# Attention phase on one core: each engine gets its own order of a pair's steps, and the second norm moves wholly to ScalarE

## The diff under test

Each engine gets its own order for the steps of an iteration, written as `on(i - k, step)`. The norm of the upper four tiles goes from DVE to ACT, in the same form as the lower four; it is taken at the end of the iteration in which the statistics were made, and so is the shift before it. Waits that the old order made needless are written out. The core of the diff:

```diff
 (PE)
-                    turn_x(f) score(c) turn_hn(b) embed(f) reduce_rows(b) turn_p(c) query(b)
-                    average(c, f) turn_sr(b) turn_a(c) keys_and_values(b) spread_values(b, 0)
-                    project(c) spread_values(b, 1)
+                    on(i, turn_x)
+                    on(i - 2, score)
+                    on(i - 1, turn_hn)
+                    on(i, embed)
+                    on(i - 1, reduce_rows)
+                    on(i - 2, turn_p)
+                    on(i - 2, average)
+                    on(i - 1, query)
+                    on(i - 2, turn_a)
+                    on(i - 1, turn_sr)
+                    on(i - 1, keys_and_values)
+                    on(i - 2, project)
+                    on(i - 1, spread_values, 1)
+                    on(i - 1, spread_values, 0)
 (ACT)
-                    keep_x(f) keep_hn(b) exponent(c) square_x(e) square_h(f) keep_q(b) keep_p(c)
-                    keep_a(c) keep_sr(b) keep_keys_and_values(b) keep_aT(c) guess_x(e)
-                    spread_keys(b) norm_n(f)
+                    on(i, keep_x)
+                    on(i - 2, exponent)
+                    on(i - 1, keep_hn)
+                    on(i, square_h)
+                    on(i + 1, square_x)
+                    on(i - 2, keep_p)
+                    on(i - 2, keep_a)
+                    on(i + 1, guess_x)
+                    on(i - 1, keep_q)
+                    on(i - 1, keep_sr)
+                    on(i - 2, keep_aT)
+                    on(i - 1, keep_keys_and_values)
+                    on(i - 1, spread_keys)
+                    on(i, norm_n)
 (POOL)
-                    center_x(e) add_bias(b) power("sr", b) power("h", f) add_beta(f) scale_x(e)
-                    spread_keys(b) power("n", f)
+                    on(i - 2, spread_keys)
+                    on(i - 1, add_bias)
+                    on(i + 1, center_x)
+                    on(i, power, "h", hr, hv)
+                    on(i - 1, power, "sr", sr, sv)
+                    on(i, add_beta)
+                    on(i, power, "n", nr, nv)
+                    on(i + 1, scale_x)
 (DVE)
-                    shift_n(b) norm_n(b) sum_x(e) shift_scores(c) weigh_keys(c) variance_x(e)
-                    stats_sr(b) variance_h(f) norm_sr(b) rstd_x(e) gain_h(f) mask_values(b, 0)
-                    stats_n(f) add_residual(c) mask_values(b, 1)
+                    on(i + 1, sum_x)
+                    on(i - 2, shift_scores)
+                    on(i - 2, weigh_keys)
+                    on(i, variance_h)
+                    on(i + 1, variance_x)
+                    on(i - 1, stats_sr)
+                    on(i, gain_h)
+                    on(i - 1, norm_sr)
+                    on(i, stats_n)
+                    on(i - 2, add_residual)
+                    on(i + 1, rstd_x)
+                    on(i, shift_n)
+                    on(i - 1, mask_values, 1)
+                    on(i - 1, mask_values, 0)
 (norm_n on ACT; DVE's norm_n is gone)
-                    for k in range(T):
-                        last = act.activation(hn[:, k * D:k * D + D], residual(p)[:, k * D:k * D + D], ACT.Identity,
-                                              scale=nr[:, k:k + 1], bias=nsh[:, k:k + 1])
-                    last.then_inc(s["n_normed"], 1)
+                    for l in range(2):
+                        for t in range(T):
+                            k = l * T + t
+                            last = act.activation(hn[:, k * D:k * D + D], residual(p)[:, k * D:k * D + D], ACT.Identity,
+                                                  scale=nr[:, k:k + 1], bias=nsh[:, k:k + 1])
+                        last.then_inc(s["n_normed"], 1)
```

More of the change, by code:

```diff
@@ L151, in attention_phase @@
         " x_summed x_mean x_centered x_squared x_sqsummed x_nv x_ln x_guess x_rstd x_normed x_turned xm_kept"
-        " conv_done h_squared h_sqsummed h_var h_rstd h_gained h_ready n_bn n_aggr n_var n_rstd n_moved n_normed n_normed_d h_biased"
+        " conv_done h_squared h_sqsummed h_var h_rstd h_gained h_ready n_bn n_aggr n_var n_rstd n_moved n_normed h_biased"
         " hn_turned hnT_kept sr_done sr_bn sr_aggr sr_var sr_rstd sr_normed srn_turned xs_kept kv_done kv_kept"
@@ L202, in scored, with on @@
             return bank(6).rearrange("p (g b k) -> p g b k", b=2, k=KEYS)
-        def stages(i):
-            return [p if 0 <= p < PAIR else None for p in (i + 1, i, i - 1, i - 2)]
+        def on(p, step, *more):
+            if 0 <= p < PAIR:
+                step(p, *more)
         with nc.Block() as block:
@@ L227, in turn_x @@
                     pe.wait_ge(s["x_normed"], 2 * p + 2)
+                    if p:
+                        pe.wait_ge(s["xm_kept"], 4 * p)
                     if p >= 2:
@@ L252, in turn_hn @@
                 def turn_hn(p):
-                    pe.wait_ge(s["n_normed"], p + 1)
-                    pe.wait_ge(s["n_normed_d"], p + 1)
+                    pe.wait_ge(s["n_normed"], 2 * p + 2)
                     if p:
@@ L279, in query @@
                     for l in range(2):
+                        pe.wait_ge(s["hnT_kept"], 2 * p + l + 1)
                         pe.matmul(bank(2 + l).rearrange("p (n o) -> p o n", o=4), w["wq"][:, :], half(hnT, l), start=True, stop=True)                          .then_inc(s["q_done"], 1)
@@ L300, in spread_values @@
                         pe.wait_ge(s["q_kept"], 2 * p + 2)
+                    elif p:
+                        pe.wait_ge(s["p_kept"], p)
                     for l in range(2):
@@ L307, in score @@
                 def score(p):
+                    pe.wait_ge(s["q_kept"], 2 * p + 2)
                     pe.wait_ge(s["k_spread_a"], 2 * p + 2)
@@ L324, in turn_p, with average @@
                     mm.then_inc(s["p_turned"], 1)
-                def average(p, f):
+                def average(p):
+                    pe.wait_ge(s["v_lo_spread"], 2 * p + 2)
                     pe.wait_ge(s["p_kept"], p + 1)
-                    if f is not None:
-                        pe.wait_ge(s["xm_kept"], 4 * (f + 1))
+                    pe.wait_ge(s["xm_kept"], 4 * min(p + 3, PAIR))
                     for l in range(2):
@@ L360, in _ @@
                 mm.then_inc(s["pe_summed"], 1)
[L361 to L389, removed]
+                for i in range(0, PAIR + 2):
+                    on(i, turn_x)
[12 more added lines that the diff above has]
+                    on(i - 1, spread_values, 0)
             @block.scalar
@@ L437, in keep_hn @@
                             act.wait_ge(s["q_done"], 2 * p)
+                            act.wait_ge(s["sr_done"], 2 * p)
                         act.activation(half(hnT, l), bank(2 + l), ACT.Identity, bias=w["n1_b"][:, 0:1],
@@ L458, in keep_keys_and_values @@
                         act.wait_ge(s["k_spread_a"], 2 * p)
+                        act.wait_ge(s["v_lo_done"], 2 * p)
                         act.wait_ge(s["v_hi_done"], 2 * p)
@@ L539, in scale_x, with power @@
                                            ALU.mult).then_inc(s["x_normed"], 1)
-                def power(name, y, v, p):
+                def power(p, name, y, v):
                     pool.wait_ge(s[name + "_var"], p + 1)
+                    if p:
+                        if name == "h":
+                            pool.wait_ge(s["h_gained"], 2 * p)
+                        if name == "sr":
+                            pool.wait_ge(s["sr_normed"], 2 * p)
+                        if name == "n":
+                            pool.wait_ge(s["n_moved"], p)
+                            pool.wait_ge(s["n_normed"], p)
                     pool.tensor_tensor(y[:, :], v[:, :], half_p[:, 0:v.shape[-1]], ALU.pow).then_inc(s[name + "_rstd"], 1)
@@ L552, in add_bias @@
                     for l in range(2):
-                        pool.wait_ge(s["n_normed_d" if l else "n_normed"], p + 1)
+                        pool.wait_ge(s["n_normed"], 2 * p + l + 1)
                         pool.tensor_tensor(tiles(half(residual(p), l)), tiles(half(residual(p), l)), widen(w["bp"][:, :], 1, T),
@@ L600, in variance_x @@
                     dve.wait_ge(s["x_sqsummed"], p + 1)
+                    if p:
+                        dve.wait_ge(s["x_rstd"], 3 * p)
                     dve.tensor_scalar(xnv[:, :], xs2[:, :], -0.5 / C, -0.5e-6, ALU.mult, ALU.add).then_inc(s["x_nv"], 1)
@@ L631, in stats_n @@
                         dve.wait_ge(s["n_moved"], p)
-                        dve.wait_ge(s["n_normed_d"], p)
                     for l in range(2):
@@ L646, in stats_n @@
                        .then_inc(s["n_var"], 1)
[L648 to L654, removed]
                 def shift_n(p):
                     dve.wait_ge(s["n_rstd"], p + 1)
-                    dve.wait_ge(s["n_normed"], p)
+                    dve.wait_ge(s["n_normed"], 2 * p)
                     dve.scalar_tensor_tensor(out=nsh[:, :], in0=nmv[:, :].rearrange("p (t k) -> p t k", k=2)[:, :, 0], scalar=-1.0,
```

(7 more changed lines are left out.)

## The computation

```python
x = x + _L0_conv_ref(_ln_c(x), ...)        # _ln_c: norm over the channels
# in _L0_conv_ref: B, CIN, D, NH, HD = 512, 32, 128, 8, 16
h = conv(x, pe_w, stride 2) + pe_b         # 16 tokens of 128 per image
h = _ln(h, pe_g, pe_beta)
hn = _ln(h, n1_g, n1_b)                    # "the second norm"
q = (hn @ wq)                              # 8 heads of 16
x_ = _ln(conv(hn as 4 x 4, sr_w, stride 2) + sr_b, sr_g, sr_beta)   # 4 keys per image
k, v = (x_ @ wkv)
attn = softmax(q @ k.T * HD ** -0.5)
h = h + (attn @ v @ wp + bp)
```

## Where the time went without the edit

| what | value |
|---|---|
| median of 3 runs | 746.85 us (745.97 to 747.52) |
| profiled execution, its own time | 744.89 us |
| span of the profile | 743.1 us |
| busy over the span: PE, DVE, ACT, POOL | 576.2, 474.8, 356.0, 278.1 us |
| eight starts of nsh, one per pair (line 659) | first 37.2 us, last 248.3 us |
| last residual of the attention phase (line 727) | 287.29 us |

### One profiled run, no edit

The page is one execution under the profiler, slowest core; times in us unless marked ns, Lnnn a source line. Parts: engine busy times, 40 slices in busy tenths (PEclk is TensorE's granted clock), DMA queues, the critical chain, the costliest instruction groups (busy, mean ns, idle before and its releaser), DMA issues. The chain is left out here.

```text
span 743.1 us, 16221 instructions
## 1 busy us (share of the span) xinstructions
PE 576.2 (78%) x6417; PEld 408.1 (55%) x6417; DVE 474.8 (64%) x1278; ACT 356.0 (48%) x705; POOL 278.1 (37%) x277
## 2 busy tenths in 40 slices
PE   1477876878768764699999997768788889748998
PEld 1457765666656653377677774233343344424886
DVE  3437476575754643755888878788788898512443
ACT  1365454655546431576666653112244444543554
POOL 3536255362553312024666555214244443430000
PEclk9777999999999995699999998588899999966998
DMA  6400000000000001000000000000000000000112
GB/s 211 167 1 1 1 2 1 2 2 1 2 1 1 2 1 43 0 1 1 1 1 2 1 1 0 2 1 3 2 3 3 2 3 3 1 0 1 67 77 86
DMA packets 2811, 13.03 MB, mean 18 GB/s; under 512 B 304, under 2 KB 560, under 8 KB 2352
## 3 DMA queue, kind: packets, MB, share of 16 engines
q1 hardware_dynamic: 2736, 11.99, 4.3%
HBM read 7.80 MB, written 4.19 MB: 16 GB/s over the span
## 5 line engine op out<-in xcount | busy, mean ns | idle before, releaser
L880 PEld LDWEIGHTS banks<-pack,f_mid 128*128 128x128 f32 x512 | 66.6, 192 | 26.8 <-issue 25.8
L870 PE MATMUL banks<-f_hnT,pack 128*128 128x512 f32 x128 | 67.4, 611 | 2.5 <-ACT f_hnT L1101 2.5
L880 PE MATMUL banks<-pack,f_mid 128*128 128x128 f32 x512 | 68.0, 276 | 0.0
L928 PE MATMUL banks<-f_pT,select 128*128 128x512 bf16 x128 | 48.0, 431 | 20.1 <-DVE f_mid L1435 12.9
L1435 DVE TENSOR_TENSOR f_mid<-banks,XA 128x512 f32<-128x512 f32 x86 | 55.2, 683 | 12.7 <-PE banks L928 12.2
L1081 ACT ACTIVATE f_mid<-banks,pack 128x512 f32<-128x512 f32 x64 | 43.8, 685 | 32.6 <-PE banks L870 30.2
L1654 DVE TENSOR_TENSOR H<-XA,Y 128x128 f32<-128x128 f32 x64 | 23.8, 372 | 37.2 <-ACT Y L1621 37.2
L1621 ACT ACTIVATE Y<-banks,r_bias 128x64 f32<-128x64 f32 x128 | 33.3, 310 | 26.5 <-PE banks L1604 26.5
L248 PE MATMUL banks<-pack,a_xm 128*128 128x128 f32 x256 | 36.9, 307 | 7.2 <-ACT a_xm L413 7.2
L429 ACT ACTIVATE a_hn<-a_h,a_nsh,a_nr 128x128 f32<-128x128 f32 x32 | 13.2, 482 | 58.9 <-DVE a_nsh L659 58.9
L945 PE MATMUL banks<-f_mid,pack 32*32 32x256 f32 x1376 | 35.1, 425 | 7.2 <-DVE f_mid L1435 6.5
(11 more groups left out here) (239 smaller groups left out, 1416.2 us busy)
## 6 DMA issues: line engine op xcount, KB each, us to landing
out<-H SPq DMA_DIRECT2D x7, 512.0 KB, 2.6
XA<-in_x SPq DMA_DIRECT2D x1, 2048.0 KB, 7.1
pack<-in_pack SPq DMA_DIRECT2D x1, 1483.0 KB, 5.8
XA<-in_x SPq DMA_DIRECT2D x2, 512.0 KB, 5.3
XA<-in_x SPq DMA_DIRECT2D x1, 1024.0 KB, 4.7
pack<-in_pack SPq DMA_DIRECT2D x1, 626.0 KB, 4.8
pack<-in_pack SPq DMA_DIRECT2D x1, 579.0 KB, 3.6
f_select<-in_select SPq DMA_DIRECT2D x1, 512.0 KB, 3.6
```

Of the source, the lines that this page charges most:

```text
L870: pe.matmul(bank(1 + g % 3), w["w1"][:, k * P:k * P + P], half(hnT, q % 2), start=True, stop=True)\
L880: mm = pe.matmul(bank(4 + q % 2)[:, t * D:t * D + D], mid[:, at:at + P], w["w2"][:, k * D:k * D + D], start=(k == 0 and t == 0), stop=(k = ...
L928: pe.matmul(bank(4 + l), select[:, e * P:e * P + P], pT[:, p * N2 + l * W:p * N2 + l * W + W], start=True, stop=True).then_inc(s[f"spread{ ...
```

## Forecast, written ahead of the run

PE was to run nearly without a gap, 27.2 us a pair; seven periods shrinking about 3 us save 21 us, the entry returns 1 to 2, so 746.9 - 20 is 727 us, range 719 to 738.

## Timing with the edit

Run time went down by 5.9%.

The changed kernel took 702.42 us in the median of 4 runs (702.12 to 702.93), the kernel before 746.41 us in runs beside it. The ratio is 0.941, 95% interval 0.9393 to 0.9426: faster by 44 us, more than twice the 20 us that were forecast and outside the range of 719 to 738.

The account below looks back on a forecast made before the run.

Parts of the forecast that it names:

- No engine is full: Attention loop before the change: 30.4 us a pair, PE working 22.9, so step order through four engines sets the period.
- The chain to the norm starts 6 to 8 us earlier against PE: Chain from h to nsh: with the early guess and gain_h moved, it starts some 6 to 8 us earlier against PE.
- PE works 22.9 us in the new period too: PE in each new attention period: 22.9 us of work, nearly without a gap.
- About 1 us for p, some 3 us of short waits and starts on PE: PE beside its work: about 1 us for p between turn_p and average, some 3 us waits and starts; 27.2 a pair.
- Seven equal periods: Attention loop: seven periods shrink by about 3 us each, 21 us together.
- 1 to 2 us lost at the entry: Entry to the attention loop: gives back some 1 to 2 us, since the next pair's scale_x stands behind the norm's power.
- the last two iterations as before: End of the attention loop: the last two iterations, mostly one chain of dependences, keep their length.
- The eight norms on ACT cost 1.65 us more: Upper four tiles' norm, DVE to ACT: 1.11 us off DVE, another 1.65 on ACT, about 18.8 there, still below PE.
- The way to slower: Attention loop: rstd_x behind add_residual, scale_x behind power n, norms before keep_x; about 1 us more a period, 754 us.

## Afterwards

### Why the prediction was wrong

The main cause of the 44 us: in the kernel before, the chain from h through its norm to the second norm stood still in DVE's program order, behind rstd_x, which waited 6.5 us for a guess that ACT made late. Behind that stood a second hold, mask_values, which waits for PE as soon as gain_h is on time (3.6 us). That chain, with the norm and keep_x on ACT, closed a loop of 30.5 us per pair. The changed orders take both waits out of it and put project ahead of PE's spreads, and the period falls to 23.3 us, of which PE works 20.8. With only the guess put back behind the keys and values, and norm_sr and rstd_x ahead of gain_h, the changed kernel took 743.07 us, beside 745.63 for the kernel before: under the new orders 40.7 of the 44 us hang on that relation. With the early guess and DVE's and POOL's new orders alone the kernel before took 719.84 us, beside 746.39: 26.6 us less.

- *No engine is full: the order of the steps sets the period, by a loop through four engines, and the late guess holds gain_h in it.* Right. The low clock behind PE's gap was not part of it: with five idle matmuls in the gap PE ran at the full clock throughout, and the period stayed at 30.51 us.
- *The chain to the norm starts 6 to 8 us earlier against PE.* It started 11 us earlier, gain_h 11.8 instead of 22.8 us behind its turn_x. Half of this is the guess; that the variance of h too is ready 5.5 us earlier (9.4 instead of 14.9 us behind turn_x) was not counted. The second hold was not named: with the guess early as the only edit the kernel before took 740.30 us, since the statistics of the norm then stood behind mask_values, which waited 3.6 us for PE. With the statistics, the shift and POOL's power moved too it took 719.84 us.
- *PE works 22.9 us in the new period too.* This is the first step that failed, a term of the sum that was sized wrongly. The 22.88 us were measured with 3.6 us of the period at a granted clock of 0.53, behind PE's gap. The same prediction took the gap away and kept the slow time. At the full clock the work is 20.8 us: 2.1 us a period.
- *About 1 us for p, some 3 us of short waits and starts on PE, 27.2 us in all, which leaves 4.3 us beside the work.* The second step that failed: 2.5 us were measured, 0.7 before average, 0.7 before keys_and_values and 1.1 before the scores, so 1.8 us a period too many. Together, 27.2 less 2.1 less 1.8 is the 23.3 us measured; a period gave 7.2 us and not 3.
- *Seven equal periods, 1 to 2 us lost at the entry, the last two iterations as before.* Wrong at both ends. The scores of the first pair came 2.9 us earlier, not later, and the first step gave 9.5 us. The last step from one pair's scores to the next was 3.1 us longer, 24.3 us at a clock of 0.79 against 21.3 at 1.00.
- *The eight norms on ACT cost 1.65 us more and stay off the path.* Right as to ACT, where they cost 1.5 us more, but what DVE is spared was put at 1.1 us. With four tiles put back on DVE the changed kernel took 711.06 us, 8.6 more: the four instructions took 4.21 us beside POOL's multiplications.
- *The way to slower: the chain through add_residual, rstd_x and scale_x, and not PE, closes the loop, and each period grows by 1 us.* The chain did come, the longer period did not. PE stands 1.1 us of each new period in front of the scores, for POOL's spread_keys, which stands behind scale_x, which stands behind rstd_x, the residual and project. From project to the scores this takes 7.7 us, and PE takes 15.6 us from the scores to project, two waits of 0.7 us among them: 23.3 together. So PE fell short of setting the period by itself. With half of PE's old order, which runs project 4.4 us later behind its turn_x, the period was 27.6 us in the mean and the time 728.34 us, 25.9 more.

Three things are not settled. DVE's and POOL's orders and the early guess brought a period of 25.5 us in the kernel before; how the last 2.2 us divide between PE's order, ACT's order and the norm was not run one by one. Why the last step of the changed kernel, and of the kernel before with the early guess, ran at a lower clock was not tested either. And the gains don't add: the late guess alone costs 40.7 us in the changed kernel, the early guess alone brings 5.3 in the kernel before.

### What to carry to other kernels

Where engines run in program order, look for the step that waits long for another engine and ask what stands behind it: a step that is itself ready, on the chain to the next iteration, should go ahead. Expect a second hold behind the first; here moving one step alone brought 5.3 us where the whole set of orders brought 44. To see which chain closes the new period, follow PE's remaining waits back, however short they are: a busy share of 20.8 in 23.3 us did not make PE the limit. When a gap of PE goes away, take PE's work from stretches at the full clock and not from the old period, and check what a step runs beside when it moves to another place on DVE.

### What the runs showed of the hardware

- Four DVE instructions of 128x128 float32, SBUF to SBUF with two scalars per partition, took 1.11 us with POOL idle and 4.21 us while POOL ran four tensor_tensor of 1.0 us each. The Trainium skill, "SBUF — State Buffer", section "SBUF: two separate sides", says that the port pair shared by DVE and GpSimd is "an exclusive lock, not a bandwidth split", where a DVE instruction in a two-port mode, or one with two inputs in SBUF, meets a GpSimd instruction; the trace agrees, with about one POOL instruction's time for each of DVE's. Where DVE reads PSUM beside POOL, as in mask_values, it kept its 0.65 to 0.7 us.
- A gap of 3.9 us was followed by 3.6 us at the low clock (granted 0.53) in a period of the kernel before. A gap of 2.2 us before the last pair's reduce_rows in the changed kernel was followed by a fall from the middle of that step on (the matmuls of reduce_rows took 1.13, then 2.08 us). A gap of 1.7 us before the scores in every period of the kernel before with DVE's and POOL's new orders was followed by none: the granted clock was 1.00 over the whole of two periods.
